# State space stage: one load of u for each scan step instead of one for two

## The diff under test

```diff
-U_STEPS = 2
-U_SLOTS = 4
-U_LEAD = U_STEPS * U_SLOTS - 2
+U_STEPS = 1
+U_SLOTS = 8
+U_LEAD = U_STEPS * U_SLOTS - 1
```

## The computation

```python
def _ssm_layer(x, A_log, Dp, W_dbc, W_dt, b_dt):
    A = -jnp.exp(A_log)
    dbc = jnp.einsum('ble,ce->blc', x, W_dbc)
    delta, Bm, Cm = jnp.split(dbc, [DT_RANK, DT_RANK + N_STATE], axis=-1)
    delta = jax.nn.softplus(jnp.einsum('blr,er->ble', delta, W_dt) + b_dt)
    dA = jnp.exp(delta[..., None] * A)
    dBx = (delta * x)[..., None] * Bm[:, :, None, :]
    # h = dA * h + dBx along the sequence
    _, hs = jax.lax.associative_scan(combine, (dA, dBx), axis=1)
    y = jnp.einsum('blen,bln->ble', hs, Cm)
    return y + Dp * x
# between layers the sequence is halved by the mean of two neighbours
```

## Where the time went without the edit

| what | value |
|---|---|
| median of 3 runs | 9758.62 us |
| the profiled execution: its time, its span | 9775.65 us, 9773.8 us |
| busy: VectorE, TensorE, GpSimd, ScalarE | 7230.7, 6863.2, 6180.4, 5504.4 us |
| all scans (L689), 3584 of them | 5902.1 us |
| DMA packets; share of the 16 engines' span | 983197; 60.5% |
| load of u, 750.0 KB: issues, median to landing | 1536, 5.8 us |
| store of u, 93.8 KB: median to landing | 4.1 us |

### Its profile

One profiled execution on the slowest core, in us unless ns is written; L12 is line 12 of the kernel. 1 busy time (PEld: TensorE's weight loads), 2 busy tenths in 40 slices (PEclk: granted clock), 3 DMA queues, 4 the chain that ended last, 5 costly groups with the idle time before them and its releaser, 6 DMA issues. The chain is left out here.

```text
span 9773.8 us, 145956 instructions
## 1 busy us (share of the span) xinstructions
PE 6863.2 (70%) x43074; PEld 2856.4 (29%) x43074; DVE 7230.7 (74%) x7063; ACT 5504.4 (56%) x11302; POOL 6180.4 (63%) x4103
## 2 busy tenths in 40 slices
PE   5677667666666667666766666666776577777888
PEld 1222222222222222222222222222222355453333
DVE  6788878888778777888878778787887555554555
ACT  4566666666566666666666666666665444443333
POOL 5777777777777777777777777777776422230000
PEclk7777777777777777777777777777777555557988
DMA  5677777777777777777777777777776433330000
GB/s 176 220 242 252 246 245 238 245 243 246 235 241 247 238 237 239 243 243 247 246 237 247 244 236 234 244 239 243 240 237 223 132 92 93 94 90 26 7 7 7
DMA packets 984045, 1940.39 MB, mean 199 GB/s; under 512 B 588360, under 2 KB 671309, under 8 KB 983197
## 3 DMA queue, kind: packets, MB, share of 16 engines
q1 hardware_dynamic: 983197, 1930.48, 60.5%
HBM read 1459.34 MB, written 438.45 MB: 194 GB/s over the span
## 5 line engine op out<-in xcount | busy, mean ns | idle before, releaser
L689 DVE TENSOR_TENSOR_SCAN h<-ps_d,b_x 128x750 f32<-128x750 f32 (+1 forms) x3584 | 5902.1, 1702 | 1266.1 <-ACT ps_d L596 809.8
L596 ACT ACTIVATE ps_d<-ps_d,decay 128x750 f32<-128x750 f32 (+2 forms) x6144 | 3452.9, 611 | 1702.2 <-PE ps_d L817 1663.7
L726 POOL TENSOR_TENSOR b_x<-b_x,b_in 128x750 f32<-128x750 f32 x2048 | 3297.4, 1642 | 909.7 <-DMA b_x<-u_rows 793.3
L817 PE MATMUL ps_d<-stack,pick 96*128 96x238 bf16 (+6 forms) x9728 | 2183.7, 340 | 1377.0 <-DVE h L689 1207.0
L729 POOL TENSOR_TENSOR b_x<-b_x,b_in 128x750 f32<-128x750 f32 (+1 forms) x1536 | 2476.0, 1640 | 981.5 <-DMA b_x<-u_rows 981.2
L846 PE MATMUL ps_y<-h,c_out 128*32 128x256 f32 x21504 | 2060.1, 473 | 604.8 <-ACT y_sb L614 302.5
L817 PEld LDWEIGHTS ps_d<-stack,pick 96*128 96x128 bf16 x9728 | 781.7, 109 | 3136.9 <-DVE h L689 2138.0
L614 ACT ACTIVATE y_sb<-ps_y 128x512 f32<-128x512 f32 (+1 forms) x1408 | 818.3, 581 | 254.7 <-PE ps_y L846 252.0
L846 PEld LDWEIGHTS ps_y<-h,c_out 128*32 128x32 f32 x21504 | 512.3, 122 | 1469.8 <-issue 787.6
L1252 POOL TENSOR_TENSOR root<-root,power 96x2 f32<-96x2 f32 x128 | 89.2, 697 | 757.1 <-DVE root L979 757.1
L1593 DVE TENSOR_TENSOR weighted<-ps_m,active 128x375 f32<-128x375 f32 x512 | 257.4, 545 | 308.0 <-ACT active L1475 303.5
(11 more groups left out here) (158 smaller groups left out, 5984.4 us busy)
## 6 DMA issues: line engine op xcount, KB each, us to landing
b_x<-u_rows SPq DMA_DIRECT2D x1536, 750.0 KB, 5.8
y_scratch<-y_sb SPq DMA_DIRECT2D x384, 768.0 KB, 7.0
b_x<-u_rows SPq DMA_DIRECT2D x256, 748.0 KB, 6.9
spread<-rel_sc SPq DMA_DIRECT2D x128, 423.0 KB
y_scratch<-y_sb SPq DMA_DIRECT2D x128, 384.0 KB, 5.1
pos<-spread SPq DMA_DIRECT2D x128, 280.5 KB
stack<-part SPq DMA_DIRECT2D x192, 93.8 KB, 5.0
y_nat<-y_scratch SPq DMA_DIRECT2D x1024, 12.0 KB, 2.8
```

The source lines that it names most:

```text
L596: last = act.activation(d, d, ACT.Exp, scale=decay[:, stage, e:e + 1])
L689: dve.tensor_tensor_scan(h[:, g % 2, place * wide:(place + 1) * wide], ps_d[:, d_slot(stage, s), 0:wide], b_x[:, slot, half:half + wide], ...
L726: last = pool.tensor_tensor(b_u, b_u, b_in[0][:, 0:n], ALU.mult)
L817: last = pe.matmul(to[:, a:b], pick[:, r, :], stack[stage][:, q, a - j * n:b - j * n], start=True, stop=True)
```

## Expected

VectorE's scans bound the state space stage, with only the waits for GpSimd's product open to change. Some 160 us won less 50 us taken back gave 9759 - 110 = 9650 us, range 9500 to 9790 with eight chances in ten.

## On the chip

The edit cost 2.1% of the run time.

The changed kernel takes 9971.16 us (median of 4 runs, 9954.24 to 9988.06) against 9757.61 us: 1.0213 times the time before, 95% interval 1.0187 to 1.0239, 213.5 us more.

The account below looks back on a forecast made before the run.

Parts of the forecast that it names:

- What bounds the stage: State space stage: VectorE's scans bound it; only waits for GpSimd's product, 404 us over the kernel, can be touched.
- the price of the added issues: SyncE's queue: 1792 more loads, 930 us of its time; 50 us taken back for later y issues and ScalarE waits.
- The gain: VectorE's waits for GpSimd's product: 265 stalls, about 0.6 us off each, some 160 us won.
- The landing: Loads of u: half-size ones land in an estimated 4.9 us, 0.9 us less than whole ones.
- The earlier release of the even steps: Loads of u on SyncE: an even step's may be issued one scan, 1.69 us, earlier; an odd step's as before.
- The way to slower: SyncE's queue: one in ten added issues delays the scan, smaller packets lengthen landings; near 9850 us, slower 0.22.

## Looking back

### Why the prediction was wrong

The forecast was 9650 us, in a range of 9500 to 9790, with faster at 0.62. Measured are 9971.16 us, and 9757.61 us before.

**Main cause.** SyncE issues every DMA of the stage in one order, and the issue of a load takes 0.52 to 0.54 us of it (medians), whether the load carries 750 or 375 KB. One load for each step adds 56 issues to the 198 that a pair of sequences had. By the traces SyncE's time in issues rises from 105.5 us of a pair's 236.4 to 141.3 us of 243.6, and its wait for a free place of `b_x`, the buffer of eight steps that the loads fill, falls from 1090.2 to 770.6 us in 3000. After a stretch of y reloads the loads of u are then further behind, GpSimd's product is late, and VectorE's waits for it grow from 437.8 to 700.2 us over the kernel. Three runs show it. The kernel before with each load issued as two back to back, at its old place and behind its old wait, took 9971.02 us. With the load left whole and a DMA of 1 KB ahead of each it took 10111.54 us. The changed kernel with the reloads of y in four issues in place of eight took 9591.46 us, with all of its loads as they are (it reads other rows of y than the reference's). The DMA engines had 258048 more packets in each of the first two and in the changed kernel, but with the 1 KB DMAs the loads still landed in 5.9 us, against 5.8 before, and the third run has 98% of the changed kernel's packets and is 380 us faster. The Trainium skill, "DMA: Bandwidth & Descriptors", section "Rules for kernel authors", says to coalesce many small transfers and that under 64 KB one pays mostly overhead. Here one load of 750 KB in place of two of 375 KB, at the same place, is worth 211 us (9759.69 against 9971.02 us), for the sake of the issuing engine.

**What bounds the stage: right in the wait, not in what can move.** The prediction named the waits for GpSimd's product, 160.3 us in 3000, and loads of u held up behind eight y reloads on SyncE's queue. That is the wait that grew. It read it as one that smaller and earlier loads would shorten. It also took this wait, scaled to 404 us over the kernel, as the only one that can be touched; over the kernel it was 437.8 us, and the waits for ScalarE moved too, from 809.8 to 722.9 us.

**The step that failed: the price of the added issues.** The prediction named 1792 added issues and put 50 us against the gain, for later y issues and waits that turn into waits for ScalarE. The number of issues was right; their length, 930 us at the median, is some 1150 us by the traces (35.8 us a pair, 32 pairs), as some issues take longer. With a DMA of 1 KB added to each whole load the kernel lost 352 us, 0.20 us for each, seven times the 50 us, which had no row under them. The waits for ScalarE fell by 87 us and did not grow. One row invites the same error: SyncE waited for a free place for 1090.2 of 3000 us, 86 us a pair, which looks like room for 35.8 us of issues. But by the trace before, over 26 pairs, only 5 us of that waiting lie in the last 56 us of a pair, while 9 of the 12 us a pair that the scans wait for a product lie there and in the first 30 us of the next. In those first 30 us SyncE waited 9.4 us before, and in the changed kernel it has 0.4 us left.

**The gain: no run measures it by itself, and its parts were off.** 160 us were expected from loads that land sooner. The nearest measure is 140 us, between a whole load behind a 1 KB DMA (10111.54 us) and two half loads back to back (9971.02 us), with GpSimd waiting for both DMAs in either; the small packets differ too, so that it comes near 160 is luck as far as is known. The landing came down by 0.4 us (5.8 to 5.4) where 0.9 was estimated, on a line from a 93.8 KB DMA that landed in 4.1 us. That one is a store to DRAM; the other DMAs of 93.8 KB in the same page, copies from SBUF to SBUF, landed in 5.0 us, from which the same line gives about 0.5. The earlier release of the even steps, 1.69 us, brought nothing on balance: 9971.16 us with it and 9971.02 us without. The Trainium skill, "SBUF — State Buffer", section "The DMA setup-cost knee (why "@ 1 MiB" ≠ asymptote)", gives each DMA a fixed part of about 2 us that doesn't shrink with its bytes. The trace agrees that most of a landing stays when the bytes are halved, and shows more than 2 us in this kernel: the 1 KB DMAs took 4.3 us in the median and 2.2 at the least.

**The way to slower: the right mechanism, undersized.** It was that one added issue in ten delays something the scan waits for and that no gain is left, and it ended at 9850 us, which is 0.05 us for each added issue; measured are 0.12 us, with whatever the loads gained already set against it. Slower had a chance of 0.22. Its other half, that smaller packets make all landings longer, isn't seen as a rule: in the changed kernel the loads landed sooner, the stores of 768 KB in 6.2 us against 7.0, and only those of 384 KB later, 6.2 against 5.1. The DMA engines' busy time rose from 60.5% of 9773.8 us to 60.5% of 9964.3 us, 115 us each for 258048 more packets on their queue.

**What stays open.** The first nine scans of a pair have 4.5 of the 7.2 us that a pair lost ahead of them, and SyncE passes the loop's branch 13.2 us after the pair's first scan and not 4.4. That this lateness sets the loss isn't borne out: with two loads back to back at the old place SyncE passes the branch 7.9 us after the first scan, and a pair takes as long, 243.8 us. A kernel with the loads moved ahead of the branch wasn't run. Why eight added issues at the end of a pair cost nothing alone and about 68 us on top of the other 48 isn't shown either. And every run that adds issues adds packets with them, so the 118 us between the two kernels whose reloads of y go out in four issues (9473.21 and 9591.46 us) aren't split between the two.

### What to carry to other kernels

Before a DMA is cut in two, count the issues of the engine that sends it: here 0.52 us each in the median, whether 1 KB or 750 KB, and 0.12 us of the kernel's time for each of 1792 added, with what smaller loads gained already set against it. An issuing queue that waits a third of the time on the average (1090.2 of 3000 us) can still be late where loads stand behind other traffic, so look at those stretches and not at its mean. In this kernel the many small issues look like the place to gain: with half as many for the y reloads it took 3% less before the change and 4% less after it (9757.61 to 9473.21 us, 9971.16 to 9591.46 us). Those kernels read other rows of y than the reference's, so this is what fewer issues would be worth, and not yet a kernel that can be used.

### What the runs showed of the hardware that wasn't expected

- The time of an issue on SyncE doesn't go with bytes: 0.519 us for 750 KB, 0.537 us for 375 KB, 0.518 us for 1 KB (medians). The whole load issued just behind a 1 KB DMA took longer, 0.607 us. The y reloads, with half the issues and twice the rows each, took 0.442 us against 0.428.
- Each added load of u brought 16 small packets: those under 512 B rose from 588360 to 617032, 28672, which is 1792 times 16. The Trainium skill, "DMA: Bandwidth & Descriptors", section "Why a DMA increments its semaphore by 16 and not by 1", says that each of up to 16 engines ends its share with an increment of its own; the count agrees.
- Costs of added issues don't add: with only the third layer's loads cut in two, 8 issues a pair more, the kernel took 9756.36 us, no more than before; with those of the first two layers, 48 more, it lost 143 us, and with all 56 it lost 211 us.
